# Row tiles 25 to 31 of a causal attention: their probabilities transposed by DMA instead of TensorE, with five smaller moves

## The edit

Six parts. (1) The probabilities of steps 21 to 27 are transposed by `dma_start_transpose` on the queue of SyncE (`a_turn`), up to four per tile; TensorE's transposes and ScalarE's copies of these tiles go. (2) The loads of weight chunks into slots that a pair (`qa`, `qb`) has freed go from the queue of SyncE to that of GpSimd (`refill`). (3) Eight loads of the second weight matrix (`w2_load` 6 to 13) are issued behind `enc_add(5)` and behind the landing of `x_turn(1)`. (4) In step `NP - 1` of the second stage, the products P5 and P7 come behind `mm1(b, 1)`, and VectorE's `red` and `quant_h` of tile b come earlier. (5) In step `NP`, `c21_first` and `c11` come ahead of `final`. (6) The two `h_turn` of tile a come ahead of the `y1_load` of the step. The slots of `ar` are given out by pairs, so that the two blocks of a pair lie side by side.

```diff
+TURN_FROM, TURN_TO = 21, 27
...
+def turned(o):
+    return TURN_FROM <= o <= TURN_TO
...
-W_SP = sorted([c for c in W_LOADS if c.prev is None or c.prev.free[0] != "sum"],
+W_SP = sorted([c for c in W_LOADS if c.prev is None or c.prev.free[0] == "q1"],
...
+W_AFTER = {id(c.prev): c for c in W_LOADS if c.prev is not None and c.prev.free[0] in ("hi", "st")}
...
-                if o >= 1:
+                if o >= 1 and not turned(o - 1):
                     for p in range(len(pairs_of(o - 1))):
                         if o == NT or pair_at(o - 1, p) == s:
                             t_out(("A", o - 1, p))
...
+            def a_turn(o, p):
+                pair = pairs_of(o)[p]
+                n = sum(width_of(o, s) for s in pair)
+                q.wait_ge(s_exp, ar.index[o, pair[-1]] + 1)
+                q.wait_ge(s_av, n_pairs[o - 2] + min(p, len(pairs_of(o - 1)) - 1) + 1)
+                lo = 512 * ar.slot[o, pair[0]]
+                q.dma_start_transpose(AT_sb(p)[:, 0:n].bitcast(I16).rearrange("p (w t) -> p w t", t=128),
+                                      med[:, 12288 + lo:12288 + lo + n].bitcast(I16)).then_inc(s_atl[p], 16)
+
+            for o in range(TURN_FROM, TURN_TO + 1):
+                for p in range(len(pairs_of(o))):
+                    a_turn(o, p)
...
+                if s < NP:
+                    h_turn(a, 0)
+                    h_turn(a, 1)
+                if s >= 2:
                     for k in (a + 4, a + 5):
                         if k < NT:
                             y1_load(k)
                 if s < NP:
-                    h_turn(a, 0)
-                    h_turn(a, 1)
...
+            def refill(c):
+                if id(c) in W_AFTER:
+                    to = W_AFTER[id(c)]
+                    q.dma_start(wslot(to.slot), w_src(to.chunk)).then_inc(s_wlp[to.slot], 16)
...
+                elif kind == "qa":
+                    q.wait_ge(s_whi, n + 1)
+                    refill(hi)
+                    if stored is not None:
+                        q.wait_ge(s_wst[stored.slot], 16 * stored.free[1])
+                        refill(stored)
                 elif kind == "qb":
                     w_store(32 + n)
+                    stored = c
...
-            q.wait_ge(s_exp, n_exp)
-            for n in range(6, 14):
-                w2_load(q, n)
...
                 if s == 0:
+                    q.wait_ge(s_exp, n_exp)
                     enc_add(4)
                     enc_add(5)
+                    q.wait_ge(s_xt, 32)
+                    for n in range(6, 14):
+                        w2_load(q, n)
...
             def at_out(o, p):
+                if turned(o):
+                    return
...
                 if s == NP:
                     fsums(p)
+                    c21_first(p)
+                    c11(p)
...
+                if s == NP - 1:
+                    red(b, 1)
+                    red(b, 2)
+                    quant_h(b)
                 if 1 <= s <= NP:
                     c22_first(p)
...
-                    if o >= 1:
+                    if o >= 1 and not turned(o - 1):
                         for p in range(len(pairs_of(o - 1))):
                             if pair_at(o - 1, p) == s:
                                 a_transp(o - 1, p)
...
-                    t.wait_ge(s_tc, tc.index["A", o, p] + 1)
+                    if turned(o):
+                        t.wait_ge(*at_ready[o, p])
+                    else:
+                        t.wait_ge(s_tc, tc.index["A", o, p] + 1)
...
                 if s < NP:
                     mm1(b, 0)
+                if s == NP - 1:
+                    mm1(b, 1)
                 if s:
                     product(p, "P5")
                     product(p, "P7")
-                if s < NP:
+                if s < NP - 1:
                     mm1(b, 1)
```

More of the change, by code:

```diff
@@ L124, in __init__ @@
         self.freed_at = None
+        self.soft = False
 HI_SLOTS = {4: 14, 5: 24}
@@ L203 @@
 W_LOADS, W_STEPS, W_STORES, W_LANDED = weight_plan()
-W_SP = sorted([c for c in W_LOADS if c.prev is None or c.prev.free[0] != "sum"],
+W_SP = sorted([c for c in W_LOADS if c.prev is None or c.prev.free[0] == "q1"],
               key=lambda c: -1 if c.prev is None else c.prev.freed_at)
+W_AFTER = {id(c.prev): c for c in W_LOADS if c.prev is not None and c.prev.free[0] in ("hi", "st")}
+for _x in range(6):
+    _n = [0, 0]
+    for _c in W_LOADS:
+        if _c.slot == _x:
+            _c.soft = id(_c.prev) in W_AFTER
+            _n[_c.soft] += 1
+            _c.nth = _n[_c.soft]
 W_NEXT = {c.prev.free[1] - 1: c for c in W_LOADS if c.prev is not None and c.prev.free[0] == "sum"}
@@ L288, in build_nc @@
         s_wld = [sem(f"s_wld{j}") for j in range(6)]
+        s_wlp = [sem(f"s_wlp{j}") for j in range(4)]
+        s_atl = [sem(f"s_atl{j}") for j in range(4)]
         s_wst = [sem(f"s_wst{j}") for j in range(4)]
@@ L513, in build_nc @@
         tc = Ring()
-        n_cp = n_sb = 0
+        n_cp = n_sb = n_pair = 0
         def t_out(key):
@@ L534, in build_nc @@
                 ns = nsup_of(o)
-                for s in blocks_of(o):
-                    ar.add((o, s), len(ar.index) % NA)
+                for pair in pairs_of(o):
+                    for n, s in enumerate(pair):
+                        ar.add((o, s), 2 * (n_pair % 3) + n)
+                    n_pair += 1
                 for s in range(ns - 2):
@@ L561, in build_nc @@
         n_exp = len(ar.index)
-        a_done = {(o, s): (s_tp, tb.index["A", o, p] + 1)
+        n_turned = {}
+        at_ready = {}
+        for o in range(TURN_FROM, TURN_TO + 1):
+            for p in range(len(pairs_of(o))):
+                n_turned[p] = n_turned.get(p, 0) + 1
+                at_ready[o, p] = (s_atl[p], 16 * n_turned[p])
+        a_done = {(o, s): at_ready[o, p] if turned(o) else (s_tp, tb.index["A", o, p] + 1)
                   for o in range(NT) for p, pair in enumerate(pairs_of(o)) for s in pair}
@@ L572, in build_nc, with landed @@
                 pf.add((i, sup), sup % NSB)
+        def landed(q, c):
+            q.wait_ge((s_wlp if c.soft else s_wld)[c.slot], 16 * c.nth)
         def w2_load(q, n):
@@ L604, in sync_prog @@
                     kind, n = c.prev.free
[L605 to L610, removed]
-                q.dma_start(wslot(c.slot), w_src(c.chunk)).then_inc(s_wld[c.slot], 16)
+                    q.wait_ge(s_wr, n)
+                q.dma_start(wslot(c.slot), w_src(c.chunk)).then_inc(s_wld[c.slot], 16)
+            def a_turn(o, p):
[6 more added lines that the diff above has]
+                                      med[:, 12288 + lo:12288 + lo + n].bitcast(I16)).then_inc(s_atl[p], 16)
+            for o in range(TURN_FROM, TURN_TO + 1):
+                for p in range(len(pairs_of(o))):
+                    a_turn(o, p)
             for j in range(4):
@@ L744, in gpsimd_prog @@
             late = [28, 29, 30, 31]
-            for kind, n, c, _ in W_STEPS:
+            stored = None
+            for kind, n, c, hi in W_STEPS:
                 if kind == "q1":
                     w_store(n)
+                elif kind == "qa":
[4 more added lines that the diff above has]
+                        refill(stored)
                 elif kind == "qb":
                     w_store(32 + n)
+                    stored = c
                 elif kind == "sum" and c in W_LAST:
@@ L783, in w_sums @@
                     if kind == "sum":
-                        q.wait_ge(s_wld[c.slot], 16 * c.nth)
+                        landed(q, c)
                         if j >= 1:
@@ L956, in rounded @@
                 def rounded(h, x):
-                    v.wait_ge(s_wld[x.slot], 16 * x.nth)
+                    landed(v, x)
                     return v.tensor_scalar(wtmp(h).bitcast(I8), wslot(x.slot), wsi[w], None, ALU.mult)
@@ L1257, in vector_prog @@
                         fsums(p)
-                if 1 <= s <= NP:
+                if 1 <= s < NP:
                     c21_first(p)
```

## What the kernel has to compute

```python
x  = encoding                                   # [8, 4096, 1024]
A  = softmax(einsum('bnd,bmd->bnm', x @ R, x) + causal_mask, axis=2)
x  = layernorm(x + A @ x)
h  = gelu(bitlinear(x, W1, b1))                 # W1 [4096, 1024]
x  = layernorm(x + bitlinear(h, W2, b2))        # W2 [1024, 4096]
# bitlinear: weights round(W / mean|W|) clipped to -1, 0, 1;
# activations round(x * 127 / max|row|); product scaled back
```

## The kernel as it stood

| | |
|---|---|
| measured time, median of 3 runs | 1535.22 us (1531.04 to 1536.76) |
| the profiled execution: time; span of its slowest core | 1540.11 us; 1537.6 us |
| spans of the 8 cores | 1524.3 to 1537.6 us |
| TensorE (PE) busy | 1481.7 us, 96% of the span |
| VectorE (DVE), ScalarE (ACT), GpSimd (POOL) busy | 926.9, 661.0, 222.9 us |
| share of PE in the chain that ended last | 89% |
| PE transposes of probabilities (line 1322) | 528 of 128x128 |
| DMA transposes, median from issue to landing | 96, 3.3 us |

### Profiler output for the unedited kernel

How to read it: one execution, slowest core, us unless ns; L and a number is a source line. 1 busy time by engine, 2 the same in 40 slices (tenths; PEclk the granted TensorE clock), 3 DMA queues, 4 the chain that set the end, 5 groups by cost and what they waited for, 6 DMA issues and landing times.

```text
span 1537.6 us, 23927 instructions; the slowest of 8 cores (1524.3 to 1537.6 us)
## 1 busy us (share of the span) xinstructions
PE 1481.7 (96%) x7636; PEld 688.8 (45%) x7636; DVE 926.9 (60%) x1786; ACT 661.0 (43%) x1046; POOL 222.9 (14%) x276
## 2 busy tenths in 40 slices
PE   6899999999999999969979999999999999999996
PEld 3445545545544544424434444444444444444442
DVE  2433355554553554357756877777787787778754
ACT  4456644535323423434434443543445354444432
POOL 1100001112343441210101101101110110110000
PEclk9999999999999999989989999999999999999999
DMA  8997568863344339964567445636643563463211
GB/s 238 219 252 222 176 197 244 245 195 103 129 129 159 107 103 281 264 109 81 93 68 128 109 69 119 130 79 98 133 113 61 119 141 92 76 130 74 52 47 62
DMA packets 145067, 209.25 MB, mean 136 GB/s; under 512 B 95792, under 2 KB 98864, under 8 KB 144944
## 3 DMA queue, kind: packets, MB, share of 16 engines
q1 hardware_dynamic: 115008, 106.52, 28.0%
q0 software_dynamic: 17408, 55.58, 19.5%
q10 hardware_dynamic: 12528, 45.62, 9.2%
HBM read 146.87 MB, written 45.09 MB: 125 GB/s over the span
## 4 chain that ended last, share of the span: by engine, by line
PE 89%; DMA 4%; DVE 2%; issue 2%; ACT 1%; SPq 0%; DVEq 0%; POOLq 0%; ACTq 0%
PE bank L1426 27%; PE pav L1466 22%; PE pav L1386 15%; PE bank L1360 14%; PE bank L1344 6%; DMA med<-med 3%; PE bank L1322 2%; PE bank L1418 1%; DMA y1pre_h<-med 1%; PE bank L1332 1%; PE bank L1310 1%; DMA big<-enc 1%; DVE stats L1107 1%; DVE med L1140 0%; ACT big L855 0%
## 5 line engine op out<-in xcount | busy, mean ns | idle before, releaser
L1360 PE MATMUL bank<-big,med 128*128 128x512 bf16 (+3 forms) x1152 | 249.4, 361 | 1.4 <-DVE med L994 1.4
L1386 PE MATMUL pav<-big,med 128*128 128x512 bf16 x1056 | 233.1, 379 | 3.0 <-ACT med L795 3.0
L1466 PE MATMUL pav<-big,med 128*128 128x512 fp8e4 x1024 | 228.8, 379 | 3.1 <-DVE med L1140 2.0
L1426 PE MATMUL bank<-big 128*128 128x512 fp8e4 x1024 | 230.0, 383 | 0.0
L1426 PE MATMUL bank<-big,med 128*128 128x512 fp8e4 x1024 | 228.3, 381 | 0.0
L855 ACT ACTIVATE big<-bank,stats 128x512 f32<-128x512 f32 x128 | 88.0, 687 | 253.2 <-PE bank L1426 250.1
L1466 PE MATMUL pav<-big 128*128 128x512 fp8e4 x768 | 173.6, 379 | 1.3 <-ACT med L937 1.3
L1386 PEld LDWEIGHTS pav<-big,med 128*128 128x128 bf16 x1056 | 102.7, 98 | 123.6 <-issue 3.6
L1014 DVE TENSOR_SCALAR_CACHE_REDUCE med<-bank 128x512 f32<-128x512 f32 x84 | 57.7, 691 | 163.6 <-PE bank L1360 159.8
L1466 PEld LDWEIGHTS pav<-big,med 128*128 128x128 f16 x1024 | 100.0, 98 | 124.4 <-issue 4.0
L1426 PEld LDWEIGHTS bank<-big 128*128 128x128 bf16 x1024 | 98.4, 99 | 123.5 <-issue 12.3
(11 more groups left out here) (111 smaller groups left out, 1503.7 us busy)
## 6 DMA issues: line engine op xcount, KB each, us to landing
med<-w1t SPq DMA_DIRECT2D x33, 512.0 KB, 7.6
y1pre_h<-med ACTq DMA_DIRECT2D x32, 512.0 KB, 5.0
med<-w2t SPq DMA_DIRECT2D x31, 512.0 KB, 4.2
med<-y1pre_h SPq DMA_DIRECT2D x24, 512.0 KB, 4.2
med<-enc POOLq DMA_DIRECT2D x24, 512.0 KB, 8.6
med<-b2r_i POOLq DMA_DIRECT2D x24, 512.0 KB, 5.6
out<-med SPq DMA_DIRECT2D x24, 512.0 KB, 3.1
med<-w1t ACTq DMA_DIRECT2D x18, 512.0 KB, 6.9
```

The source lines that it names most:

```text
L1360: mm = t.matmul(b[:, 0:w], encR(e)[:, 128 * (qi % 4):128 * (qi % 4 + 1)], efm(e, 512 * s, 512 * s + w), start=(e == 0), stop=(e == 7))
L1386: mm = t.matmul(pav[:, 512 * hf:512 * (hf + 1)], AT_sb(p)[:, 128 * n:128 * (n + 1)], etm(bb)[:, 512 * hf:512 * (hf + 1)], start=(last == 1 ...
L1426: mm = t.matmul(bank[pf.slot[i, sup]][:, :], xf[:, 128 * d:128 * (d + 1)], w1tb(d)[:, 512 * sup:512 * (sup + 1)], start=False, stop=(d == 7))
L1466: mm = t.matmul(pav[:, 512 * half:512 * (half + 1)], fm(a)[:, 128 * c:128 * (c + 1)], w2b(b, c), start=(first and c == 0), stop=(c == 15), ...
```

## Measured

Run time went up by 1.5%.

The changed kernel took 1558.22 us (median of 4 runs, 1556.95 to 1560.77), the kernel before 1535.99 us beside it: a ratio of 1.0153, 95% interval 1.0126 to 1.018. It is slower by about 22 us. The profiled execution took 1557.09 us, the span of its slowest core is 1555.5 us.

A forecast was written before the change was run, and what follows sets the result against it. The prediction took TensorE, busy for 96% of the span, to bound the kernel. Savings of 11 us (transposes), 6 (hand-over) and 2 (tail) made 19 us off, giving 1516 us, range 1505 to 1527.

The forecast's parts named there:

- the transposes: Attention steps 21 to 27: 203 TensorE transposes at about 55 ns each leave its program, 11 us off.
- the hand-over: Start of the second stage: tile 1's transpose lands in about 4 us instead of 13.65, 6 us off.
- the tail: Last steps: waits of 1.99 and 1.11 us go, a bank wait of about 1 us comes, net 2 us off.
- The weight loads that moved to GpSimd's queue: Loads into slots freed by a pair: they move on a queue with slack, counted as nothing.
- The eight weight loads behind the transpose of tile 1: Start of second stage: they meet the transposes of h and tile 2, so 6 us of about 11 count.
- The rival that the forecast named: Attention stage: DMA transposes at 8.5 us take 34 us per tile against 27; 1565 us, slower at chance 0.03.

## Review

### Why the prediction was wrong: a queue order that was not priced, and gains that the hand-over kept

The forecast was 1516 us, faster by 19; measured were 1558.22 us, slower by 22. It had three terms (11 us for the transposes, 6 for the hand-over to the second stage, 2 for the tail) and took the rest of the change to cost nothing.

**The main cause is the swap on SyncE's queue, and the forecast had no term for it.** This is the step that failed: of the six parts, the one that puts the two transposes of h ahead of the step's pair of loads of later tiles (`y1_load`) was left at nothing, without a reason. The loads now go out some microseconds later in each of twelve steps, because the transposes ahead of them wait for VectorE's rounding of h. GpSimd's accumulating loads wait for them, and behind these in its program stands the rstd (one over the standard deviation) of the next tile, which does not need them. VectorE waits for that rstd at the head of a normalization, 107.7 us over the kernel where it was 14.9, and its next work is to empty the bank of a product: between the hand-over and the last steps TensorE's waits went from 8.0 to 21.4 us (13.4 more), and that stretch from 787 to 805 us. Most of the rest of these 18.4 us goes with slower matmuls: the 768 of the waiting group took 178.6 us over the kernel instead of 173.6. Behind some of the waits a product of 16 took 5.30 us instead of 3.45; TensorE had idled 2.03 us right before it, and the granted clock was 0.60 in that stretch (0.50 in its second half, the lower of the two levels, 1.2 GHz), against 1.00 in the ones around it. These figures compare the slowest cores; by the medians over the eight cores the stretch grew by 24.6 us.

With the swap undone the kernel took 1535.58 us; with the swap alone on the kernel before, 1562.39 us; with all of the change and the rstd moved ahead of the accumulating loads, 1534.96 us. These three settle the cause and the way in which it acts. SyncE has spare time, but the order in which it takes its waits is a path.

**The transposes: right, but the gain did not reach the end.** 203 transposes at an estimated 55 ns were to save 11 us; the stretch from step 20 to step 30 became 11.3 us shorter. No product waited for a DMA transpose. The weight loads that moved to GpSimd's queue, put at nothing, cost TensorE nothing either: VectorE's wait for such loads grew from 6.2 to 36.9 us, and TensorE has no wait between 365 and 600 us. But without the swap the kernel was no faster than before (ratio 0.9999, 0.9977 to 1.0022), so these 11 us and the other two terms together were worth nothing at the end.

**The hand-over: this is where most of them went.** The forecast counted 6 us gained; from the attention product of step 30 to tile 2 it took 9.1 us longer on the slowest cores, 6.4 by the medians of the cores. With the swap undone these medians are 67.4 us where it was 60.7, then 777.6 us from tile 2 to the last odd tile where it was 775.6, and 68.9 us from there to the end where it was 67.9: of the 11.3 us some 7 are lost at the hand-over and 3 behind it.

The wait ahead of tile 1 (10.41 us) did go. What the forecast missed is that the transpose of tile 0 stands at the end of SyncE's queue, behind six weight loads. Its data were ready at about 604.4 us, 9.4 us earlier than before (613.8), but it went out at 618.5 us, where it had gone out at 616.4. In both kernels the last of these loads held it; before, nobody noticed, as TensorE had attention work until 630.5 us, while now it was through with that at 621.2. The six loads began to go out 9.0 us earlier (585.68 us, 594.67 before) and took 32.72 us to issue instead of 21.65, with the DMA engines busy all the time (a share of 0.98 to 1.07 in every 8 us from 576 to 624).

With the swap undone and this transpose ahead of four of the loads the kernel took 1528.57 us against 1535.58 without that move (ratios to the kernel before 0.9972 and 0.9999), so some 4 to 7 us of the lost gain were only a matter of order. The Trainium skill ("DMA: Bandwidth & Descriptors", section "Queues, rings and completion order") says that the descriptors of one queue are consumed in ring order on each DMA engine. That move fits, but does not separate this order from the order of issue: the transpose left at 601.3 us instead of 617.0 and TensorE began at 620.4 instead of 626.9, though landing took 17.82 us instead of 8.63.

**The eight weight loads behind the transpose of tile 1: right that they would meet the next transposes, too hopeful on the balance.** Of some 11 us it counted 6 as kept; nothing was. In the changed kernel tile 2 waited 12.23 us, for a GELU that stood on ScalarE behind the cast of tile 0's h; a transpose of that h took 19.71 us from issue to landing. With the swap undone, the loads put back to their old place as well made no difference (1536.15 against 1535.58 us), with a wait of 21.3 us ahead of tile 0; held back further, until tile 2's transpose had landed, they gave 1536.27 us, with waits of 9.4 us ahead of tile 0 and 11.9 us in a product. In all three places the loads met, on the slowest core, some transpose that TensorE needed. That no place would help is argued from three and is not shown; two cores speak against it. With the loads in their old place, the transpose of tile 0 was about 4 us ahead of them on these two, TensorE waited 2.9 and 4.0 us there, and they ended at 1514.1 and 1510.1 us, the slowest of the eight at 1533.9.

**The tail: right on what it would cost, wrong on what it would give.** The moves in the last two steps were to save 3.1 us of waits (1.99 and 1.11) for 1 us of a bank wait, 2 us net. The bank wait came (0.93 us), the wait of 1.11 us fell away and the other stayed, at 2.08; from the last tile's first half to the end it took 67.2 us instead of 67.5. P5 and P7 were moved behind the last tile's first product so that its h would be ready earlier, but the casts of that h did not start earlier against the products: ScalarE takes two squares of finished tiles first, and these wait for P3 and P4. The rows after:

```profile
1518.97 1.06 ACT L924 ACTIVATE junk<-med 128x1024 fp8e4<-128x1024 f32 x1 [2.30 <-DVE med L1199]
...
1520.03 1.97 ACT L859 CAST med<-med 128x1024 f16<-128x1024 int8 x2
...
1528.32 7.07 PE L1529 MATMUL pav<-big,med 128*128 128x512 fp8e4 x32 [2.08 <-DVE med L1194]
```

The first row is the second square, which waited for P4's result; the casts follow at once, and the sums of h and the next product hang on them.

**The rival that the forecast named did not happen.** Slow DMA transposes in the attention stage were to cost 49 us and give 1565 us; TensorE's wait for them is absent from the trace. That the measured 1558 us lies near that figure is chance.

### What to carry to other kernels

Price every swap on an in-order queue, also on one that moves no critical bytes: follow what the later item lets go on, through the order of each engine that waits for it, until it ends on the busy engine. A small result that others wait for should not stand behind a wait that it does not need; moving one 0.6 us operation ahead of two loads was worth about 23 us here (1558.22 to 1534.96). When work leaves the bound engine ahead of a stage change, look for what else stands between the stages: the next thing to end last may be a queue full of loads. And compare more than the slowest cores: one wait of 7.7 us on a single core of the kernel before hid a quarter of the loss in the steps.

### What the runs showed of the hardware that was not expected

The DMA transposes had a median of 3.3 us to landing over the kernel, before and after. Among weight loads it was far more: with the swap undone, the transpose of tile 2, among the eight loads, took 15.71 us in the chain, and 5.39 us with the loads held back until it had landed. Moved ahead of four of the six loads on its own queue, the transpose of tile 0 still took 17.82 us. Issue itself was held up too: the last weight loads on SyncE's queue took 18.36 us to issue three, and all six 32.72 us (21.65 before).
